# Another order of the set-up: fusion weights first, Wo into the ring after the key fusion, constants on ScalarE's queue

## The diff under test

SyncE's queue loads the first two chunks of x and the hyperplanes, then waits for the key fusion's bias (`bias_mm` 1) before it loads Wo, now into the first 16,384 columns of `ring`, where the key fusion's sources were. The other x chunks and bo follow. The constants and `cols` are issued by ScalarE. VectorE scales Wo (ScalarE did), between the two bias steps. TensorE's means over Wo and its eight rows of ln_b with Wo move behind the fusions, into tile 0 of the loop, as do VectorE's eight centerings and the sum into `boB`. The expert slots are turned by four, so that the first three gathers go where the query fusion's sources were, and the next four follow as Wo's staging comes free, at every second block of tile 0.

```diff
--- before.py
+++ after.py
@@ -163,9 +163,11 @@
         vchain, pchain = sem("vchain"), sem("pchain")
 
         def wo_stage(j):
-            if j < 4:
-                return xs[2 + j][:]
-            return (xnb, gate, trig[0], trig[1])[j - 4][:]
+
+            return ring[:, j * 2048:(j + 1) * 2048].bitcast(F32)
+
+        def slot(n):
+            return (n + 4) % NSL
 
         def ring_cols(k, ec):
 
@@ -186,19 +188,15 @@
 
         @blk.sync
         def _(sy):
-            sy.dma_start(out=xs[0][:], in_=x_h[0:128, :]).then_inc(x_in[0], 16)
-            for n, _, _ in consts:
-                sy.dma_start(out=C[n][:], in_=const_h[n].ap()[:]).then_inc(consts_in, 16)
+            for c in range(2):
+                sy.dma_start(out=xs[c][:], in_=x_h[c * 128:(c + 1) * 128, :]).then_inc(x_in[c], 16)
             sy.dma_start(out=H_sb[:], in_=hyp_h.rearrange("(p j) k -> p (j k)", j=NJ)).then_inc(consts_in, 16)
-            sy.dma_start(out=cols[:], in_=cols_h).then_inc(cols_in, 16)
-            sy.dma_start(out=xs[1][:], in_=x_h[128:256, :]).then_inc(x_in[1], 16)
+            sy.wait_ge(bias_mm, 1)
             for j in range(NJ):
                 sy.dma_start(out=wo_stage(j), in_=w_h["woT"][j * 128:(j + 1) * 128, :]).then_inc(wo_in[j], 16)
-            sy.dma_start(out=boB[:], in_=bo_h.partition_broadcast(128)).then_inc(bo_in, 16)
-            sy.wait_ge(wo_set, NJ)
-            sy.wait_ge(lnb_mm, 1)
             for c in range(2, NXS):
                 sy.dma_start(out=xs[c][:], in_=x_h[c * 128:(c + 1) * 128, :]).then_inc(x_in[c], 16)
+            sy.dma_start(out=boB[:], in_=bo_h.partition_broadcast(128)).then_inc(bo_in, 16)
             for c in range(NCH):
                 p = c % NXS
                 sy.wait_ge(out_set, c + 1)
@@ -264,10 +262,10 @@
                 if n >= NSL:
                     g.wait_ge(f_half, n - NSL + 1)
                 g.indirect_dma_start(
-                    out=ring[:, (n % NSL) * HALF:(n % NSL + 1) * HALF], out_offset=None, in_=ew_rows,
+                    out=ring[:, slot(n) * HALF:(slot(n) + 1) * HALF], out_offset=None, in_=ew_rows,
                     in_offset=IndirectOffsetOnAxis(idx[(c // 2) % 2][:, col:col + 1], 0),
                     element_offset=0, bounds_check=bc_reg, oob_is_err=False,
-                ).then_inc(exp_in[n % NSL], 16)
+                ).then_inc(exp_in[slot(n)], 16)
 
             def add_bo(c):
                 g.wait_ge(xr_set, c + 1)
@@ -277,15 +275,16 @@
             g.wait_ge(memsets, 9)
             rstd(0)
             rstd(1)
-            g.wait_ge(bias_mm, 1)
-            for n in range(4):
-                gather(n)
             g.wait_ge(bias_mm, 2)
-            for n in range(4, NSL):
+            for n in range(3):
                 gather(n)
             for t in range(NT + 1):
                 for i in range(NJ):
                     cA = 2 * (t - 1)
+                    if t == 0 and i % 2 == 1:
+                        g.wait_ge(wo_set, i + 1)
+                        g.wait_ge(lnb_mm, i + 1)
+                        gather(3 + i // 2)
                     if i == 0 and t + 1 < NT:
                         rstd(2 * t + 2)
                     if i == 3 and t + 1 < NT:
@@ -303,6 +302,9 @@
 
         @blk.scalar
         def _(s):
+            s.dma_start(out=cols[:], in_=cols_h).then_inc(cols_in, 16)
+            for n, _, _ in consts:
+                s.dma_start(out=C[n][:], in_=const_h[n].ap()[:]).then_inc(consts_in, 16)
             s.preload_act_table(AF.Silu)
 
             def xn_bf16(c):
@@ -369,6 +371,8 @@
                 s.wait_ge(f_half, 4 * (c + 1))
                 if c > 0:
                     s.wait_ge(out_set, c)
+                else:
+                    s.wait_ge(lnb_mm, NJ)
                 s.activation(out=gate[:], in_=fps[:], func=AF.Silu, scale=0.5).then_inc(silu_set, 1)
 
             for c in range(2):
@@ -376,11 +380,6 @@
                 xT_copy(c, 0)
                 xT_copy(c, 1)
             ceT_copy(0)
-            s.wait_ge(cols_in, 16)
-            for j in range(NJ):
-                s.wait_ge(wo_in[j], 16)
-                s.activation(out=wo[:, j * D:(j + 1) * D], in_=wo_stage(j), func=AF.Copy,
-                             scale=cols[:, C_G + j:C_G + j + 1]).then_inc(wo_scaled, 1)
             for n in range(32):
                 k, j, h = n // 16, (n // 2) % 8, n % 2
                 s.wait_ge(fuse_mm, n + 1)
@@ -390,8 +389,6 @@
             s.wait_ge(psc_set, 1)
             s.wait_ge(bias_set, 2)
             s.wait_ge(memsets, 9)
-            s.wait_ge(wo_set, NJ)
-            s.wait_ge(lnb_mm, 1)
             for t in range(NT + 1):
                 for i in range(NJ):
                     u = 8 * t + i
@@ -604,22 +601,12 @@
             proj_mask(0)
             choose(0)
             for j in range(NJ):
-                if j > 0:
-                    v.wait_ge(lnb_mm, j)
-                inst = v.tensor_scalar(out=xn_c[:, 0:128], in0=rnd[:, 0:128],
+                inst = v.tensor_scalar(out=gate[:, j * 128:(j + 1) * 128], in0=rnd[:, 0:128],
                                        scalar1=cols[:, C_B + j:C_B + j + 1],
                                        scalar2=None, op0=ALU.mult)
-                inst.then_inc(lnb_set, 1)
-            v.wait_ge(wo_mean, 1)
-            v.wait_ge(wo_scaled, NJ)
-            for j in range(NJ):
-                v.scalar_tensor_tensor(out=wo[:, j * D:(j + 1) * D], in0=wo_stage(j),
-                                       scalar=cols[:, C_G + j:C_G + j + 1], in1=ops[:],
-                                       op0=ALU.mult, op1=ALU.subtract).then_inc(wo_set, 1)
-            v.wait_ge(bo_in, 16)
-            v.wait_ge(lnb_mm, NJ)
-            v.tensor_tensor(out=boB[:], in0=boB[:], in1=fps[:], op=ALU.add).then_inc(boB_set, 1)
-            for k in range(2):
+            inst.then_inc(lnb_set, 1)
+
+            def bias_cols(k):
                 v.wait_ge(bias_mm, k + 1)
                 bcl = bcol[:, 8 * k:8 * k + 8]
                 ch.step(v.tensor_tensor, out=bcl, in0=cols[:, C_BKP + 8 * k:C_BKP + 8 * k + 8],
@@ -627,6 +614,21 @@
                 ch.wait()
                 v.tensor_tensor(out=bcl, in0=bcl, in1=msc[:, BS + 16 * k + 1:BS + 16 * k + 16:2],
                                 op=ALU.add).then_inc(bias_set, 1)
+
+            def wo_center(j):
+                if j == 0:
+                    v.wait_ge(wo_mean, 1)
+                v.scalar_tensor_tensor(out=wo[:, j * D:(j + 1) * D], in0=wo_stage(j),
+                                       scalar=cols[:, C_G + j:C_G + j + 1], in1=ops[:],
+                                       op0=ALU.mult, op1=ALU.subtract).then_inc(wo_set, 1)
+
+            bias_cols(0)
+            for j in range(NJ):
+                v.wait_ge(wo_in[j], 16)
+                v.tensor_scalar(out=wo[:, j * D:(j + 1) * D], in0=wo_stage(j),
+                                scalar1=cols[:, C_G + j:C_G + j + 1], scalar2=None,
+                                op0=ALU.mult).then_inc(wo_scaled, 1)
+            bias_cols(1)
             rT_ones = rT[:].rearrange("p (b n) -> p b n", n=130)
             v.memset(rT_ones[:, :, 128:129], 1.0).then_inc(ones_set, 1)
 
@@ -669,6 +671,12 @@
                         r_stats(cA + i // 4)
                     if i == 7 and nxt:
                         proj_mask(t + 1)
+                    if t == 0:
+                        wo_center(i)
+                    if t == 0 and i == 7:
+                        v.wait_ge(bo_in, 16)
+                        v.wait_ge(lnb_mm, NJ)
+                        v.tensor_tensor(out=boB[:], in0=boB[:], in1=fps[:], op=ALU.add).then_inc(boB_set, 1)
                     if i == 1 and 0 < t < NT:
                         choose(t)
 
@@ -711,6 +719,8 @@
                 te.wait_ge(r_set, 8 * t + 8)
                 if c > 0:
                     te.wait_ge(s1_set, c)
+                else:
+                    te.wait_ge(wo_set, NJ)
                 for i in range(NJ):
                     mm = te.matmul(ops[:, 0:129], rT_cols(t, i, k, 128), rT_cols(t, i, k, 129),
                                    start=(i == 0), stop=(i == NJ - 1))
@@ -721,14 +731,16 @@
                 if p < 8:
                     n = 4 * c + p // 2
                     if p % 2 == 0:
-                        te.wait_ge(exp_in[n % NSL], 16 * (n // NSL + 1))
+                        te.wait_ge(exp_in[slot(n)], 16 * (n // NSL + 1))
                     if p == 0 and c > 0:
                         te.wait_ge(silu_set, c)
+                    elif p == 0:
+                        te.wait_ge(boB_set, 1)
                     for q in range(2):
                         jl = (p % 2) * 2 + q
                         j = (p // 2 % 2) * 4 + jl
                         for h in range(2):
-                            at = (n % NSL) * HALF + jl * D + h * 512
+                            at = slot(n) * HALF + jl * D + h * 512
                             mm = te.matmul(fps[:, h * 512:(h + 1) * 512],
```

(29 more changed lines are left out.)

## The program it belongs to

```python
def layer(x, ...):                      # x: 8 x 4096 x 1024, fp32; one batch entry per core
    xn = layernorm(x)                   # no gain, no bias
    # recurrent part
    key, value, query = xn @ Wk.T + bk, xn @ Wv.T + bv, xn @ Wq.T + bq
    key_phase   = tanh(key   @ Wkp.T + bkp) * phase_scale
    query_phase = tanh(query @ Wqp.T + bqp) * phase_scale
    mem_real = cumsum(value * cos(key_phase))   # within chunks of 64 tokens
    mem_imag = cumsum(value * sin(key_phase))
    ret = (mem_real * cos(query_phase) + mem_imag * sin(query_phase)) / sqrt(1024)
    s = xn + layernorm(ret, ln_g, ln_b) @ Wo.T + bo
    # gate: two of 64 experts (1024 x 1024 each) per chunk of 128 tokens
    proj = mean(xn over the chunk) @ hyperplanes            # 6 signs
    e1 = bits of (proj > 0);  e2 = e1 with the weakest bit flipped
    g = silu(0.5 * (xn @ E[e1] + xn @ E[e2]))
    return x + s * g
```

## The kernel as it stood

| | |
|---|---|
| time before, median of 3 runs | 1236.34 us (1231.95 to 1292.68) |
| profiled execution, its own time | 1233.09 us |
| span of its slowest core (core 7) | 1231.4 us; all cores 1216.9 to 1231.4 |
| TensorE (PE) busy | 1026.9 us, 83% |
| VectorE (DVE) busy | 785.5 us, 64% |
| ScalarE (ACT) busy | 577.9 us, 47% |
| GpSimd (POOL) busy | 311.5 us, 25% |
| mean granted TensorE clock, core 7 | 0.904 of full |
| tile 0 of the loop on TensorE | 131.5 to 189.3 us |

### Profiler output for the unedited kernel

How to read it: one execution, slowest core, us unless ns; L and a number is a source line. 1 busy time by engine, 2 the same in 40 slices (tenths; PEclk the granted TensorE clock), 3 DMA queues, 4 the chain that set the end, 5 groups by cost and what they waited for, 6 DMA issues and landing times.

```text
span 1231.4 us, 20471 instructions; the slowest of 8 cores (1216.9 to 1231.4 us)
## 1 busy us (share of the span) xinstructions
PE 1026.9 (83%) x6352; PEld 686.6 (56%) x6352; DVE 785.5 (64%) x1411; ACT 577.9 (47%) x985; POOL 311.5 (25%) x330
## 2 busy tenths in 40 slices
PE   1699878979798897979798897879797987979886
PEld 1344665647465565656475665656474755656552
DVE  2130366776766666776776666767767666667774
ACT  1323454555455454545454544545554554545451
POOL 2001102313232323323133323333132323233221
PEclk9999887989988888988898888889889888889998
DMA  9996803868797887868797887979687978878696
GB/s 193 205 196 100 147 1 66 167 128 172 137 172 154 144 171 142 168 141 169 141 177 126 170 167 131 169 142 171 128 174 139 171 147 158 166 142 156 129 179 133
DMA packets 34238, 184.39 MB, mean 150 GB/s; under 512 B 4180, under 2 KB 4180, under 8 KB 17620
## 3 DMA queue, kind: packets, MB, share of 16 engines
q0 software_dynamic: 22752, 144.71, 69.6%
q1 hardware_dynamic: 11380, 38.38, 9.4%
HBM read 311.01 MB, written 16.78 MB: 266 GB/s over the span
## 4 chain that ended last, share of the span: by engine, by line
PE 51%; issue 21%; DVE 14%; ACT 7%; DMA 3%; POOL 2%; DVEq 1%; SPq 0%; ACTq 0%; POOLq 0%
PE kq L753 11%; PE fps L732 10%; PE msc L693 10%; PE vps L753 6%; PE ops L744 4%; DVE bst L47 3%; PE kq L791 3%; DVE ub L558 3%; PE msc L685 2%; ACT xnbf L314 2%; DMA ring<-ew,idx 2%; PE fps L770 2%; DVE gate L586 2%; PE vps L791 1%; ACT gate L372 1%
## 5 line engine op out<-in xcount | busy, mean ns | idle before, releaser
L732 PE MATMUL fps<-ring,xnT 128*128 128x512 bf16 x1024 | 295.0, 417 | 42.7 <-ACT gate L372 39.4
L339 ACT ACTIVATE trig<-ub 128x512 f32<-128x512 f32 x128 | 80.6, 630 | 379.3 <-DVE ub L558 379.3
L517 DVE SCALAR_TENSOR_TENSOR prod<-vps,cols_sb,trig 128x512 f32<-128x512 f32 x128 | 95.9, 749 | 244.9 <-PE vps L753 226.0
L266 POOL DMA_INDIRECT ring<-ew,idx x128 | 165.9, 1296 | 215.6 <-PE msc L800 102.4
L732 PEld LDWEIGHTS fps<-ring,xnT 128*128 128x128 bf16 x1024 | 106.9, 106 | 133.9 <-issue 72.9
L753 PE MATMUL kq<-xnT,wcq 128*128 128x256 bf16 x1024 | 178.1, 332 | 0.0
L526 DVE TENSOR_TENSOR_SCAN prod<-smask,prod 128x512 f32<-128x512 bf16 x128 | 155.6, 1216 | 0.1
L753 PE MATMUL vps<-xnT,wv 128*128 128x256 bf16 x1024 | 143.2, 286 | 0.3 <-DVE prod L517 0.3
L753 PEld LDWEIGHTS kq<-xnT,wcq 128*128 128x128 bf16 x1024 | 117.4, 118 | 42.1 <-issue 7.8
L744 PE MATMUL ops<-wo,rT 128*128 128x512 bf16 x512 | 135.8, 391 | 3.1 <-DVE dst L572 3.1
L753 PE MATMUL kq<-xnT,wck 128*128 128x256 bf16 x1024 | 135.5, 276 | 1.0 <-DVE rT L631 1.0
(11 more groups left out here) (104 smaller groups left out, 1207.0 us busy)
## 6 DMA issues: line engine op xcount, KB each, us to landing
xs<-x SPq DMA_DIRECT2D x32, 512.0 KB
out<-xs SPq DMA_DIRECT2D x32, 512.0 KB, 9.1
ring<-wkG POOLq DMA_DIRECT2D x1, 2048.0 KB, 22.7
ring<-wkpT POOLq DMA_DIRECT2D x1, 2048.0 KB, 45.4
ring<-wqG POOLq DMA_DIRECT2D x1, 2048.0 KB, 59.5
wv<-wvT POOLq DMA_DIRECT2D x1, 2048.0 KB, 83.2
xs<-woT SPq DMA_DIRECT2D x4, 512.0 KB, 20.9
ring<-ew,idx POOLq DMA_INDIRECT x128, 15.3
```

The costliest lines, as they stand in the source:

```text
L266: g.indirect_dma_start(out=ring[:, (n % NSL) * HALF:(n % NSL + 1) * HALF], out_offset=None, in_=ew_rows, in_offset=IndirectOffsetOnAxis(id ...
L339: s.activation(out=trig[p][:, 512:1024], in_=ub[p][:], func=AF.Abs).then_inc(abs_set, 1)
L517: v.scalar_tensor_tensor(out=prod[:].rearrange("p (a n) -> p a n", n=256), in0=vps[:, 0:256].unsqueeze(1).to_broadcast([128, 2, 256]), sca ...
L732: mm = te.matmul(fps[:, h * 512:(h + 1) * 512], xnT[t % 3][:, j * 256 + k * 128:j * 256 + (k + 1) * 128], ring[:, at:at + 512], start=(p = ...
```

## Timing with the edit

The edit saved 1.0% of the run time.

The changed kernel takes 1221.64 us (median of 4 runs, 1219.51 to 1222.1) against 1234.65 us for the kernel before: a ratio of 0.9898, 95% interval 0.9871 to 0.9926. It is 1.0% faster, about 13 us. The kernel before had one execution of 1292.68 us in a slower state of the chip; it counts in the median and not in the ratio, which compares executions in the faster state alone.

The account below looks back on a forecast made before the run. The prediction took the kernel around the change to be bound first by loads, then by TensorE. It summed 1236 - 30 (earlier loop start) + 15 (longer tile 0) = 1221 us and predicted 1220 us, range 1203 to 1234.

Parts of the forecast that it names:

- a gain of 30 us in front of the loop: Before the main loop: with fusions starting earlier, the loop starts at about 101 us instead of 131.5, about 30 us gained.
- The fusions start at 36 to 40 us: Ahead of the loop: key sources land at about 33 us, TensorE's opening lasts until about 39; fusions start at 36-40, not 72.
- loop start of 101 us: Start of the main loop: about 101 us instead of 131.5, with fusions keeping 59 us plus 6 us added.
- 6 us more for a cold start: In the fusions: 6 us added to their 59, since TensorE's first busy stretch ran at half speed (3.77 against 1.97 us per row).
- Wo lands and is scaled during the query fusion: Ahead of the loop: Wo has 25 us of the query fusion to land and be scaled, so it delays nothing.
- 15 us given back in tile 0: First tile: about 31 us of added TensorE work, partly taken by some 13 us idle; growth 5 to 20 us, likeliest 15.
- The centerings fit beside VectorE's other work: Tile 0: VectorE's eight centerings of 1.27 us each fit beside its 31 busy us.
- The 15 later tiles don't change: Main loop after tile 0: the 15 later tiles keep their time.
- The way to the slower side: Tile 0 wholly at half clock, absorbing nothing (+37), fusions cold and late (gain only 25): 1248 us; slower given 0.02.

## Afterwards

### Why the prediction was right, and which step of it was not

The changed kernel took 1221.64 us, 13 us less than before; 1220 us had been forecast, from a gain of 30 us in front of the loop and 15 us given back in its first tile. The gain in front came as forecast. The 15 us came near the measured loss by luck: its errors cancelled.

**Main cause of the outcome.** TensorE reaches the main loop 33.4 us earlier (98.1 against 131.5 us on core 7) and gives 17.1 us back in the first tile. What is really gained is the earlier and cheaper work in front. With all Wo work put back in front of the loop, behind the fusions, the kernel took 1222.31 us, the same: its first block comes 13.7 us later than in the changed kernel, and its first tile is 13.3 us shorter. Against the kernel before, its core 7 reached the loop 15.9 us sooner, and the two traces divide it. TensorE's first long work starts at 35.7 instead of 43.8 us: 8.1 us. Means and fp32 rows take 18.9 instead of 28.3 us (24.8 of it the rows, which the forecast put at 24.9), 9.3 us less by unrounded starts: before, the first three rows took 3.8 us each and the other five 2.0, each behind a step of VectorE; now eight take 13.7. The fusions, which now have the slow first products, take 1.5 us more.

**The fusions start at 36 to 40 us: right, at the low end.** They start at 36.1 us, when the second key source is there. It had been put at 33 us and landed at 36.0, against 48 before with Wo's 4 MB on the same engines. The forecast's loop start of 101 us had been added up from the low end too (36 + 59 + 6). With the constants back on SyncE's queue the start moved from 35.7 to 39.7 us in the mean of eight cores, and block 0 by 4.4 us, so their move brings about 4 us, by ending TensorE's opening before the source lands.

**6 us more for a cold start: too much.** The first 16 products took 5.97 us instead of 3.45, so 2.5 us. The forecast had priced it from the fp32 rows, of which three took 1.8 us more each than the others. That is why the loop starts at 98 and not at 101 us. Why the first products are slow isn't shown: the profile gives a granted clock of 1.00 for 36.1 to 42.1 us here, and for 43.8 to 55.5 us in the kernel before, where two of the slow rows and most of the third lie.

**Wo lands and is scaled during the query fusion: right.** TensorE doesn't wait for it at the start of the loop.

**15 us given back in tile 0: near in size, wrong in its terms.** The forecast took TensorE's added work, 31 us at a granted clock of 0.76, and let some 13 us of idle time absorb part of it. The step that failed is the absorbing. On core 7 TensorE's idle time up to block 8 didn't shrink, it went from 13.3 to 14.9 us.

- The waits. TensorE stood 6.6 us at the start of tile 1 for VectorE's sum into the bias row, which is new, and 8.3 us for normalized chunks (9.6 before). GpSimd has a wait for a free slot of `ring` ahead of the rstd steps that the chunks need. With the rstd steps ahead of that wait, and no work left out, tile 0 fell from 65.6 to 61.7 us and the time to 1217.96 us; with the last row and the sum one block earlier too it fell to 58.6, and TensorE's idle time to 6.9. So 7.0 of the 13.4 us by which the tile grew come back by order alone. The other 6.4 weren't divided between the rows, the centerings (whose cut gave 1.3 us in the changed kernel) and what is left of the waits.
- The price of the work. Rows and means cost 18.6 + 5.3 = 23.9 us (by the groups of instructions of the tile) and not 31. Most of that is the forecast's own sum: its 19 us at the full clock, divided by its 0.76, are 25 and not 31. And 31 less all 13 us of idle time are 18, so that the 15 didn't follow from its terms.
- The clock. It was granted at 0.84 over the tile, not 0.76, and at 1.00 from 105 to 123 us. With that the tile's 200 feature products took 28.1 us instead of 34.7 (core 7, up to block 8), a gain that the forecast didn't count. In the other direction: with seven of the eight rows cut to 4 columns, 11.8 us less of their work, the granted clock fell from 0.86 to 0.73, the features took 5.7 us back and the waits 3.6, and tile 0 became only 2.4 us shorter.

The third point bears on a page. The Trainium skill, page "TensorE: Matmul & The Clock Gate", section "What's actually happening", says that the throttled state is the default and activity releases it. This case's traces agree: the same features ran at 0.86 with the rows among them and at 0.73 without.

**The centerings fit beside VectorE's other work: nearly right.** Cut from 1024 to 32 columns they gave tile 0 only 1.3 us back.

**The 15 later tiles don't change: right.** The lead over the kernel before, mean of eight cores, was 14.4 us at the start of tile 1 and 12.9 us at the chunk-mean copy for the last tile.

**The way to the slower side** needed tile 0 wholly at half clock and nothing absorbed. Nothing was absorbed, but the clock went up with the added work, so the first half of that rival didn't come.

### What to carry to other kernels

When set-up work moves into the first iteration of a loop, idle time of the busiest engine there is no measure of what it will absorb: look for what waits stand in the other engines' in-order lists ahead of steps that iteration depends on, and place waits for freed buffers behind them. Try the same work undivided in front of the loop as well. Here that took the same time, and the gain was that the load-bound start was used for the right sources; only with the order mended did the work in the first tile pay, by 7.9 us at the start of the second (with both orders changed) and by 4.3 us in the time (1217.96 against 1222.31 us, with the rstd steps ahead of the slot wait alone). An ablation of matmuls has to be read together with the granted clock, since the clock can take back what the cut gives.

### What the runs showed of the hardware

- When TensorE's rows in a tile full of waits were cut by 11.8 us, its granted clock went from 0.86 to 0.73; busy time fell by only 6.3 us in all (47.74 to 41.48).
- All eight cores run the fusions together, and on core 7 the products there kept 216 ns each for 512 columns (1.73 us for 8), at a granted clock of 1.00, for about 55 us; on cores 0, 3 and 5 it was 1.00 from 43 to 95 us too.
- The second key source landed at 48 us with 4 MB of Wo on the same engines and at 36 us without. `cols`, 32 KB, landed 12.4 us after its issue on SyncE's queue, behind x's first chunk and the constants, and 13.2 us after it (core 1) with Wo out of the way. On ScalarE's queue, where it is the first issue, it landed after 5.5 us (core 2) and 6.2 us (core 7). Queue and place in the queue weren't tried apart.
